# First mixture: split second layer of experts 4 to 7 with features on the partitions

**Profile.** The page is one execution under the profiler, slowest core; times in us unless marked ns, Lnnn a source line. Parts: engine busy times, 40 slices in busy tenths (PEclk is TensorE's granted clock), DMA queues, the critical chain, the costliest instruction groups (busy, mean ns, idle before and its releaser), DMA issues.

```text
span 100.2 us, 1969 instructions; the slowest of 8 cores (99.4 to 100.2 us)
## 1 busy us (share of the span) xinstructions
PE 93.0 (93%) x693; PEld 87.0 (87%) x693; DVE 73.8 (74%) x260; ACT 65.3 (65%) x142; POOL 7.5 (7%) x19
## 2 busy tenths in 40 slices
PE   5999999999999999999989999999999979878680
PEld 5997999999899998879978999999999958757470
DVE  5455767855498699867874995777999886883872
ACT  5156959645845681777447977877777658957760
POOL 1000000018000000038500000000000000000000
PEclk9999999999999999999999999999999999999998
DMA  2999999992000000000000000091000000000001
GB/s 62 152 263 309 314 319 331 339 335 92 0 3 7 0 0 0 0 0 7 0 0 0 0 3 7 13 292 65 0 0 0 7 0 0 0 0 0 0 3 52
DMA packets 2473, 7.45 MB, mean 74 GB/s; under 512 B 280, under 2 KB 800, under 8 KB 2336
## 3 DMA queue, kind: packets, MB, share of 16 engines
q1 hardware_dynamic: 2464, 7.33, 24.4%
HBM read 7.19 MB, written 0.14 MB: 73 GB/s over the span
## 4 chain that ended last, share of the span: by engine, by line
PE 84%; DVE 8%; ACT 3%; issue 2%; DVEq 0%
PE y L1041 15%; PE z L976 8%; PE z L978 8%; PE z L977 8%; PE y L963 5%; PE y L968 4%; PE z L984 4%; PE y L976 2%; PE y L977 2%; PE y L978 2%; DVE xh L538 2%; PE y L1136 2%; PE z L1071 1%; PE SA L999 1%; PE z L1206 1%
## 5 line engine op out<-in xcount | busy, mean ns | idle before, releaser
L400 ACT ACTIVATE hidden<-z,early_params 128x256 f32<-128x256 f32 x72 | 29.9, 471 | 14.3 <-PE z L978 13.4
L976 PE MATMUL z<-xT_hi,w_hi 128*128 128x256 f32 x64 | 19.1, 298 | 0.0
L978 PE MATMUL z<-xT_hi,w_lo 128*128 128x256 f32 x64 | 18.0, 281 | 0.0
L977 PE MATMUL z<-xT_lo,w_hi 128*128 128x256 f32 x64 | 18.0, 281 | 0.0
L1041 PE MATMUL y<-w_raw,hidden 128*128 128x128 f32 x136 | 16.6, 276 | 0.0
L1041 PEld LDWEIGHTS y<-w_raw,hidden 128*128 128x128 f32 x136 | 15.9, 192 | 0.2
L976 PEld LDWEIGHTS z<-xT_hi,w_hi 128*128 128x128 f32 x64 | 12.1, 189 | 0.2 <-issue 0.2
L977 PEld LDWEIGHTS z<-xT_lo,w_hi 128*128 128x128 f32 x64 | 12.1, 189 | 0.1
L978 PEld LDWEIGHTS z<-xT_hi,w_lo 128*128 128x128 f32 x64 | 12.1, 188 | 0.0
L715 DVE TENSOR_TENSOR h_lo<-hidden,h_hi 128x512 fp32r<-128x512 f32 x14 | 9.7, 690 | 2.0 <-ACT h_hi L428 1.8
L963 PE MATMUL y<-w_hi 128*128 128x256 f32 x54 | 7.8, 292 | 0.0
(11 more groups left out here) (244 smaller groups left out, 189.9 us busy)
## 6 DMA issues: line engine op xcount, KB each, us to landing
w_raw<-w SPq DMA_DIRECT2D x8, 512.0 KB, 10.7
side_params<-side SPq DMA_DIRECT2D x1, 1221.0 KB, 15.7
w_raw<-w SPq DMA_DIRECT2D x2, 256.0 KB, 5.2
w_bc<-w_rows SPq DMA_DIRECT2D x1, 512.0 KB, 4.4
w_bc<-w_rows SPq DMA_DIRECT2D x1, 384.0 KB, 5.0
early_params<-early SPq DMA_DIRECT2D x1, 171.0 KB, 2.5
x_res<-x SPq DMA_DIRECT2D x1, 128.0 KB, 2.8
out<-x_res SPq DMA_DIRECT2D x2, 64.0 KB, 1.5
```

What stands on the lines that cost most here:

```text
L400: last = act.activation(h_of(q, i + n2), z[j % Z_BANKS][:, n2 * TOK:(n2 + 1) * TOK], ACT.Silu, bias=bias1(q, i + n2))
L976: pe.matmul(dst, hi, m_hi, start=start, stop=False)
L977: pe.matmul(dst, hi, m_lo, start=False, stop=False)
L978: return pe.matmul(dst, lo, m_hi, start=False, stop=stop)
```

**Timings so far.**

| what | before |
|---|---|
| time, median of 3 | 102.42 us (102.13 to 102.47) |
| profiled execution: time / span | 101.97 us / 100.2 us |
| PE, PEld busy | 93.0 us (93%), 87.0 us (87%) |
| DVE, ACT, POOL busy | 73.8 us (74%), 65.3 us (65%), 7.5 us (7%) |
| chain that ended last | PE 84%, DVE 8%, ACT 3%, issue 2% |
| granted TensorE clock of the cores | 0.995 to 1.000 |

**Computes.**

```python
x = x + 0.5 * _L0_ffn_ref(_layernorm(x), ...)      # first mixture (the one changed)
x = x + _L0_attn_ref(_layernorm(x), ...)           # state space
x = x + 0.5 * _L0_ffn_ref(_layernorm(x), ...)      # second mixture
...                                                # channel mixing, splats, channel mixing

def _L0_ffn_ref(x, ...):
    gates = softmax(relu(xf @ Wr1 + br1) @ Wr2 + br2)
    tg, ti = top_k(gates, 2);  tg = softmax(tg / 2)
    out = silu(xf @ Ws1 + bs1) @ Ws2 + bs2         # shared expert
    for e in range(8):
        h = silu(xf @ We1[e] + be1[e]) @ We2[e] + be2[e]
        out = out + sum(tg * (ti == e), -1)[:, None] * h
    return out
```

**Modification.** Experts 4 to 7 get the split second layer in the first mixture too: ScalarE makes the high half of each pair of hidden, VectorE the low half, and TensorE twelve 128x256 fp32r products per expert into one bank with features on the partitions. VectorE weighs each expert's result by gate rows spread over the partitions (an added store and broadcast load) and sums the four in acc; TensorE turns the two tiles of acc between the two halves of expert 8, and VectorE adds them to x. The low halves of w2 are made by GpSimd, in the order 1, 2, 4, 5, 3, 6, 7; the high halves are made after pairs 3, 4, 5, 6, 7, 8 and 11. The gate difference and the turn of the gates come one pair earlier.

```diff
@@ -51,6 +51,12 @@
 SECOND_SPLITS = list(range(1, LAST))
+FEATURE = (4, 5, 6, 7)
+SECOND_ORDER = [1, 2, 4, 5, 3, 6, 7]
 def is_split(j):
@@ -209,7 +215,7 @@
             return (y + [SF, SA])[Y_BANK_OF[q]]
-        f_last = (y[LAST % Y_BANKS], SA)
+        f_last, f_acc_T = (y[LAST % Y_BANKS], SA), (SF, y[0])
         def f_out(q, t):
@@ -243,6 +249,9 @@
         f_z, f_h, f_y, f_added, f_bias_mm = (
             sem(n) for n in ("f_z", "f_h", "f_y", "f_added", "f_bias_mm"))
+        f_hi_made, f_low_made, f_pair_mm, f_read, f_summed, f_turned = (
+            sem(n) for n in ("f_hi_made", "f_low_made", "f_pair_mm", "f_read", "f_summed", "f_turned"))
+        f_rows_stored, f_rows_spread = sem("f_rows_stored"), sem("f_rows_spread")
         z_ready, h_ready, h_hi_made, h_hi_scalar, h_split, y_step, y_read = (
             sem(n) for n in ("z_ready", "h_ready", "h_hi_made", "h_hi_scalar", "h_split", "y_step", "y_read"))
@@ -274,7 +283,18 @@
         def f_adds(q):
-            return TILES * (q + (q > BIAS_BEHIND))
+            return TILES * q
+        F_BIASED = TILES * (BIAS_BEHIND + 2)
+        def feature_buffer(j):
+            return (j - 2 * FEATURE[0]) % SPLIT_BUFS
+        def feature_freed(eng, j):
+            n = j - 2 * FEATURE[0] - SPLIT_BUFS
+            if n >= 0:
+                eng.wait_ge(f_pair_mm, n + 1)
         split_pairs = [j for j in range(PAIRS) if is_split(j)]
@@ -307,6 +327,12 @@
                 if q == 6:
                     sp.dma_start(side[:, :], side_in).then_inc(side_loaded, 16)
+            sp.wait_ge(wT_read, 1)
+            sp.dma_start(w_rows[:, :], wT[1:Q, :]).then_inc(f_rows_stored, 16)
+            sp.wait_ge(f_rows_stored, 16)
+            f_rows = w_rows[FEATURE[0] - 1:FEATURE[-1], :].unsqueeze(0).to_broadcast([P, len(FEATURE), TOK])
+            sp.dma_start(w_bc[:, FEATURE[0] - 1:FEATURE[-1], :], f_rows).then_inc(f_rows_spread, 16)
             sp.wait_ge(wT_read, 2)
             sp.dma_start(w_rows[:, :], wT[1:Q, :]).then_inc(w_stored, 16)
             sp.wait_ge(w_stored, 16)
@@ -332,6 +358,13 @@
                                               sp_("conv_w_rows", lo=n * P, hi=(n + 1) * P), ALU.mult)
                 last.then_inc(pool_setup, 1)
+            def second_low(k):
+                q = SECOND_ORDER[k]
+                pool.wait_ge(w2_hi_made, k + 1)
+                pool.tensor_tensor(wt(w_lo, 2, q), raw(2, q), wt(w_hi, 2, q).bitcast(F32), ALU.subtract)\
+                    .then_inc(w2_split, 1)
             def setup_mixing():
                 pool.wait_ge(pool_setup, 1)
                 pool.tensor_scalar(mix[0][:, :], sp_("wkT"), sp_("mu_k"), None, ALU.mult)
@@ -352,6 +385,8 @@
             pool.iota(expert_no_i[:, :], pattern=[[1, E]], base=0, channel_multiplier=0).then_inc(pool_consts, 1)
             pool.wait_ge(dve_consts, 1)
+            for k in range(len(SECOND_ORDER)):
+                second_low(k)
             setup()
             state_space()
             setup_mixing()
@@ -405,11 +440,19 @@
                 act.wait_ge(w_loaded[q], 16)
                 act.activation(wt(w_hi, 2, q), raw(2, q), ACT.Copy).then_inc(w2_hi_made, 1)
+            def feature_high(j):
+                feature_freed(act, j)
+                act.wait_ge(f_h, j + 1)
+                act.activation(h_hi[feature_buffer(j)][:, :], h_pair(j), ACT.Copy).then_inc(f_hi_made, 1)
             def mixture_first():
                 router(0)
                 for j in range(PAIRS):
                     act.wait_ge(f_z, j + 1)
                     hidden_of(j).then_inc(f_h, 1)
+                    if j // 2 in FEATURE:
+                        feature_high(j)
                     if j == 0:
                         gate_tanh_logits(0)
                     if j == DIFF_AT[0]:
@@ -633,13 +676,6 @@
                 dve.tensor_tensor(wt(w_lo, 1, q), raw(1, q), wt(w_hi, 1, q).bitcast(F32), ALU.subtract)\
                     .then_inc(w1_split, 1)
-            def second_low(k):
-                q = SECOND_SPLITS[k]
-                dve.wait_ge(w2_hi_made, k + 1)
-                dve.tensor_tensor(wt(w_lo, 2, q), raw(2, q), wt(w_hi, 2, q).bitcast(F32), ALU.subtract)\
-                    .then_inc(w2_split, 1)
             def take(q):
                 dve.wait_ge(f_y, q + 1)
@@ -651,10 +687,41 @@
             def take_last(t):
-                dve.wait_ge(f_y, LAST + t + 1)
-                dve.wait_ge(f_added, f_adds(LAST) - TILES + t + 1)
-                dve.scalar_tensor_tensor(tile(x, t), f_out(LAST, t), half_gates[:, t, LAST:Q], tile(x, t),
-                                         ALU.mult, ALU.add).then_inc(x_done, 1)
+                dve.wait_ge(f_y, FEATURE[0] + t + 1)
+                dve.wait_ge(f_added, F_BIASED if t == 0 else F_BIASED + 2)
+                return dve.scalar_tensor_tensor(tile(x, t), f_out(LAST, t), half_gates[:, t, LAST:Q], tile(x, t),
+                                                ALU.mult, ALU.add)
+            def take_features(t):
+                dve.wait_ge(f_turned, t + 1)
+                dve.wait_ge(f_added, F_BIASED + 1 if t == 0 else F_BIASED)
+                return dve.scalar_tensor_tensor(tile(x, t), f_acc_T[t][:, 0:P], 0.25, tile(x, t), ALU.mult, ALU.add)
+            def feature_low(j):
+                b = feature_buffer(j)
+                feature_freed(dve, j)
+                dve.wait_ge(f_hi_made, j - 2 * FEATURE[0] + 1)
+                dve.tensor_tensor(h_lo[b][:, :], h_pair(j), h_hi[b][:, :].bitcast(F32), ALU.subtract)\
+                    .then_inc(f_low_made, 1)
+            def weigh_feature(k):
+                q = FEATURE[k]
+                dve.wait_ge(f_pair_mm, 2 * k + 2)
+                dve.wait_ge(f_rows_spread, 16)
+                if k > 2:
+                    dve.wait_ge(f_summed, k - 2)
+                dst = weighted[k % 2] if k else acc
+                dve.tensor_tensor(dst[:, :], y[q % Y_BANKS][:, 0:TOK], w_bc[:, q - 1, :], ALU.mult).then_inc(f_read, 1)
+            def sum_feature(k):
+                dve.wait_ge(f_read, k + 1)
+                if k > 1:
+                    dve.wait_ge(f_summed, k - 1)
+                dve.tensor_tensor(acc[:, :], acc[:, :], weighted[k % 2][:, :], ALU.add).then_inc(f_summed, 1)
             def take_bias():
@@ -680,25 +747,29 @@
                 take(1)
                 first_split(3)
                 gate_rows(0)
+                first_split(4)
                 take(2)
-                second_low(0)
-                first_split(4)
+                feature_low(8)
+                first_split(5)
+                feature_low(9)
                 take(3)
+                feature_low(10)
+                first_split(6)
                 take_bias()
-                second_low(1)
-                first_split(5)
-                take(4)
-                second_low(2)
-                first_split(6)
-                second_low(3)
-                take(5)
+                feature_low(11)
                 first_split(7)
-                second_low(4)
-                take(6)
+                feature_low(12)
+                feature_low(13)
+                weigh_feature(0)
+                weigh_feature(1)
+                feature_low(14)
+                sum_feature(1)
+                feature_low(15)
+                weigh_feature(2)
                 first_split(8)
-                second_low(5)
-                second_low(6)
-                take(7)
+                sum_feature(2)
+                weigh_feature(3)
+                sum_feature(3)
             def split(j):
@@ -804,10 +875,12 @@
                     dve.tensor_scalar(tile(xh, t), tile(x, t), mv[:, t, 0:1], a_r2[:, t:t + 1], ALU.subtract, ALU.mult)\
                         .then_inc(ln_xh, 1)
-                take_last(0)
+                take_last(0).then_inc(f_added, 1)
+                take_features(0).then_inc(x_done, 1)
+                take_features(1).then_inc(f_added, 1)
                 tile_statistics(LN_A, 0)
                 tile_moments(LN_A, 0)
-                take_last(1)
+                take_last(1).then_inc(x_done, 1)
                 tile_statistics(LN_A, 1)
                 inner_rstd(0)
                 tile_moments(LN_A, 1)
@@ -1030,13 +1103,40 @@
                         pe.wait_ge(w1_split, FIRST_SPLITS.index(q) + 1)
                         split_first(j).then_inc(f_z, 1)
+                def feature_second(j):
+                    q, half = divmod(j, 2)
+                    if half == 0 and q - Y_BANKS < FEATURE[0]:
+                        pe.wait_ge(f_added, f_adds(q - Y_BANKS) + TILES)
+                    elif half == 0:
+                        pe.wait_ge(f_read, q - Y_BANKS - FEATURE[0] + 1)
+                    pe.wait_ge(w2_split, SECOND_ORDER.index(q) + 1)
+                    pe.wait_ge(f_low_made, j - 2 * FEATURE[0] + 1)
+                    b = feature_buffer(j)
+                    for n2 in range(2):
+                        i = 2 * half + n2
```

(26 more changed lines are left out.)

**After the run.** The kernel now needs 4.8% more time.

The changed kernel takes 107.4 us, the median of 5 runs, against 102.42 us before; the ratio is 1.0475, with a 95% interval of 1.0446 to 1.0505. It is slower by 5.0 us, where 101.4 us was forecast.

The account below looks back on a forecast made before the run. The prediction took TensorE's own time in the first mixture as the bound. A net saving of 1.2 us less 0.25 us at the end gave about 1.0 us gained: 101.4 us, range 100.8 to 102.5.

Parts of the forecast that it names:

- TensorE is the limit and its own time counts: First mixture: the chain of waits is unbroken TensorE work, and ScalarE's idle time is spent waiting for it.
- The split form saves 4 x 0.35 us and the turns cost 0.22 us: Experts 4 to 7 on TensorE: 1.43 us split against 1.78 plain each, 1.4 us saved; net of turns 1.2 us.
- ScalarE keeps up: First mixture: ScalarE needs at most 1.57 us a pair against TensorE's 1.43, with overlap and lookahead, so no lasting wait.
- The rival named: Experts 4 to 7: ScalarE falls behind and TensorE waits, 8 x 0.14 plus 1.0 us, ending near 103.0; slower given 0.12.
- GpSimd has time for its seven.: First mixture: GpSimd can make the seven low halves of w2; no cost was put on it.
- VectorE takes about one microsecond more: First mixture: added low halves, weighings and sums, less work given up, net about one microsecond, with VectorE a quarter idle.
- The spread of the gate rows comes in time: First mixture: the spread of the rows has several microseconds before its first reader.
- The last weighing and sum, about 0.8 us, just fit behind the first half of expert 8: End of first mixture: VectorE's last weighing and sum, about 0.8 us, fit behind 0.89 us of expert 8.
- The two more takes push the last take by 0.3 us: Ahead of tile 0's statistics: two more takes of 0.3 us push the last by about 0.3 us, part hidden by setup products.

**Why the kernel became slower, and where the prediction went wrong.**

The main cause: the low halves of w2 were moved to GpSimd, and while one of its 128x512 subtractions runs (1.27 us), a VectorE subtraction, gate row, cast or tensor_scalar whose inputs all lie in SBUF waits for its end, however small it is. Four ran end to end from 14.9 us on, just where VectorE makes the gates and splits the first-layer weights that TensorE needs next. Two gate rows of 128x8 took 2.49 us instead of 0.36, and the stretch from the gates to the end of the next cast took 5.2 us instead of 1.6. With the low halves left out and all else kept, the changed kernel took 101.19 us (ratio 0.9924); with nothing but the low halves moved and ordered as in the change, and the high halves, the gate difference and the turn of the gates at their new places, the kernel before took 107.36 us (1.0521). The new places are in both kernels, and without GpSimd's low halves they cost nothing. So the move, with the places that the change gave it, accounts for the loss.

The path of the loss, on the slowest core: TensorE waited 3.6 us for low halves of first-layer weights and 0.7 us for one of hidden. The second wait came by a detour: GpSimd's setup products, queued behind the low halves of w2, ran at 35.55 instead of 23.47 us, and three of them in a row held a low half of hidden for 1.93 us in place of 0.69. After the longer wait TensorE's clock was granted at 0.50, and one expert's plain second layer took 2.75 us in place of 1.78, six first-layer products 1.58 us in place of about 0.96. That is about 1.0 + 0.6 us, and the four terms make 5.9 us, near the 6.0 us between the spans of the slowest cores (105.6 us, and 99.6 us with the low halves left out). The clock's part is not the same everywhere: core 1 waited 3.2 us as well, kept its clock at 1.00, and was done in 103.6 us.

- TensorE is the limit and its own time counts: this held before the change, but the change itself ended it. Its share of the chain went from 84% to 59%; with the low halves left out it was 74%, with no wait of TensorE for VectorE or ScalarE in the first mixture.
- The split form saves 4 x 0.35 us and the turns cost 0.22 us, so about 1 us is gained: borne out where the low halves were left out, which gained 0.9 us (102.07 to 101.19). A product took 0.12 us there, as the sum has it. The turns took 0.44 us, not 0.22.
- ScalarE keeps up, and being too slow there was named as the strongest way to a loss: ScalarE did keep up in that kernel, with no wait of TensorE for it in the first mixture. The rival named was the wrong one. Its price was also added up wrongly: 8 x 0.14 + 1.0 us on top of the forecast of 101.4 us is 103.5 us, not 103.0.
- **The step that failed:** "GpSimd has time for its seven." This took GpSimd's cost to the rest at nothing: it asked only if GpSimd had idle time. It did: the seven took 8.8 us, and no engine is shown to wait for one. What was not asked is what its busy time does to VectorE: in its place the runs show 3.6 + 0.7 us of waits of TensorE behind held VectorE instructions and 1.6 us at the lower clock. The trace before held a small sign: with GpSimd's setup running, a CAST of 0.42 us took 0.52 us at 22.20. GpSimd's instructions there took 0.2 to 0.6 us each, so the trace could not show what one of 1.27 us would do.
- VectorE takes about one microsecond more, in a stage where it is a quarter idle: right. With the low halves left out it was busy for 74.9 us against 73.8 before, and nothing waited for it. It was no room for more: given the low halves back, VectorE had hardly a gap left and the kernel took 104.41 us (1.0251).
- The spread of the gate rows comes in time: it did; no wait for it shows.
- The last weighing and sum, about 0.8 us, just fit behind the first half of expert 8: nearly. With the low halves left out the turns began 0.96 us after the last product ahead of that half, which itself takes 0.89 us, so TensorE stood idle for 0.07 us.
- The two more takes push the last take by 0.3 us: missed. With the low halves left out it began at 38.42, 0.04 us after TensorE's end at 38.38, as before the change (38.99 after 38.95). The turns, 0.22 us longer than forecast, gave part of the room; where the rest came from is not shown.

The traces show which instructions are held. With two inputs in SBUF, the 128x8 gate row took 1.25 us instead of 0.18 and a 128x2 subtraction 1.09 instead of 0.15; the tensor_scalar of 128x18 took 1.22 us instead of 0.18, the cast 0.91 instead of 0.42. Not held were the take, whose other large input is in PSUM, 0.61 us for two both with and without GpSimd beside it, and a reduction with one input in SBUF, 0.17 us. The Trainium skill, page "SBUF — State Buffer", section "Who interferes with whom", says that VectorE and GpSimd share one pair of SBUF ports under an exclusive lock that is held for a whole instruction; that a VectorE instruction with two SBUF inputs contends for it with a GpSimd instruction that reads SBUF, and one in a 2-port mode (which copies, casts and tensor_scalar can enter) with any GpSimd instruction; and that one with at most one SBUF input outside those modes does not. The traces agree in each of these cases. They differ from a hold of one instruction in one place: behind GpSimd's three setup products of 128x128, 0.45 us each, a VectorE subtraction came to its turn only after the third, while between the low halves of w2, whole or in quarters, it came after the one that ran. Why is not shown.

Left open: which order would let VectorE keep the low halves at no cost, whether a later start of GpSimd's work alone would do, and what GpSimd's setup products would cost if they stood ahead of the low halves; none was tried.

**What to carry to other kernels.**

Before work goes to an idle GpSimd, list the VectorE instructions that will run beside it and ask which of them take all their inputs from SBUF: two inputs, a cast or a tensor_scalar were held here, an instruction with one of its two inputs in PSUM was not. Each can wait for a whole GpSimd instruction, and a tiny one ahead of TensorE's next weights costs as much as a large one. Look also at what GpSimd had to do before: work that it did in a quiet place can be pushed onto a busy one. If the move must be made, keep GpSimd's instructions short (quarters brought 107.4 us, a ratio of 1.0475, to 103.28 us, 1.0129) and apart (the same seven two pairs apart cost 1.6 us, packed 5.3 us), away from short chains of small VectorE steps. And a quarter of idle time in VectorE is no room if the gaps lie between waits that follow TensorE's pace.

**What the runs showed of the hardware.**

- GpSimd's subtraction of 128x512 fp32 took 1.277 us, VectorE's 0.69 us. Among back-to-back low halves of w2 on GpSimd, VectorE got one held instruction through after each, so the 128x8 gate rows came at a pace of 1.25 us; among three setup products it got none.
- GpSimd is held too: its 128x128 subtraction took 0.45 us while VectorE was idle and 0.91 us beside VectorE's 128x512 subtraction, 0.62 us on average.
- After TensorE had stood idle for 3.2 us, its clock fell to 0.50 on core 4 and not on core 1 of the same run; their spans differ by 2.0 us, of which 0.4 us is core 4's longer wait for w_lo and about 1.6 us the lower clock.
